# Feed-forward of a graph network: high-part products of all row blocks ahead of the low-part ones, and an earlier split of the next input

**Profile.** How to read it: one execution, slowest core, us unless ns; L and a number is a source line. 1 busy time by engine, 2 the same in 40 slices (tenths; PEclk the granted TensorE clock), 3 DMA queues, 4 the chain that set the end, 5 groups by cost and what they waited for, 6 DMA issues and landing times.

```text
span 5354.7 us, 106404 instructions
## 1 busy us (share of the span) xinstructions
PE 3918.5 (73%) x27129; PEld 3087.0 (58%) x27129; DVE 4035.5 (75%) x19356; ACT 1597.6 (30%) x3181; POOL 3570.6 (67%) x3629
## 2 busy tenths in 40 slices
PE   5567777777777777775777777777777777588887
PEld 4455555555555555554555555555555555477776
DVE  5667777777777777766888888888888888556656
ACT  2323323323333333322222222222222222233333
POOL 0077777777777777767777777777777777244453
PEclk8778888887887888886777777777777777799898
DMA  4444444444444444434555555555555555222332
GB/s 129 116 120 124 121 123 123 121 124 122 122 123 123 122 123 123 122 101 125 140 143 143 140 142 144 138 144 143 140 143 143 139 143 141 75 67 61 77 77 54
DMA packets 424028, 648.49 MB, mean 121 GB/s; under 512 B 134116, under 2 KB 314236, under 8 KB 423667
## 3 DMA queue, kind: packets, MB, share of 16 engines
q0 software_dynamic: 162816, 458.71, 33.4%
q1 hardware_dynamic: 260887, 186.89, 12.7%
HBM read 562.02 MB, written 84.24 MB: 121 GB/s over the span
## 4 chain that ended last, share of the span: by engine, by line
POOL 49%; issue 30%; DVE 9%; PE 6%; DMA 4%; ACT 1%; SPq 1%; DVEq 0%; POOLq 0%; ACTq 0%
POOL G L576 44%; POOL hid_lo L603 4%; PE p_acc L756 3%; DMA G<-table,src_w 2%; DMA xg<-in_x 1%; DVE G L1363 1%; ACT hs L944 1%; DVE x L1231 1%; POOL x_lo L598 1%; DVE rs L1145 1%; PE p_st L683 1%; DMA src_w<-spad 1%; DVE onehot_b L1161 1%; PE p_st L837 0%; PE p_rows L723 0%
## 5 line engine op out<-in xcount | busy, mean ns | idle before, releaser
L576 POOL DMA_INDIRECT G<-table,src_w x3392 | 3226.8, 951 | 1318.8 <-issue 1267.5
L756 PE MATMUL p_acc<-G,onehot 128*128 128x265 f32 x6784 | 2196.3, 486 | 119.5 <-DVE G L1363 110.9
L756 PEld LDWEIGHTS p_acc<-G,onehot 128*128 128x128 f32 x6784 | 1604.4, 245 | 497.9 <-DVE G L1363 117.2
L1363 DVE TENSOR_TENSOR G<-G,p_h 128x512 f32<-128x512 f32 x1696 | 1086.3, 677 | 16.4 <-DVE x L1231 10.5
L1161 DVE TENSOR_SCALAR onehot_b<-node_iota_b,dloc 128x128 bf16<-128x128 bf16 x3392 | 740.1, 260 | 0.1
L683 PE MATMUL p_st<-ident_b,onehot_b 128*128 128x128 bf16 x3392 | 307.3, 243 | 516.2 <-DVE onehot_b L1161 516.2
L927 ACT COPY hT<-p_xt 128x256 f32<-128x256 f32 x212 | 78.9, 372 | 1880.1 <-PE p_xt L707 1880.1
L683 PEld LDWEIGHTS p_st<-ident_b,onehot_b 128*128 128x128 bf16 x3392 | 224.4, 108 | 623.2 <-issue 320.7
L903 ACT COPY onehotT<-p_st 128x1024 bf16<-128x1024 bf16 x424 | 426.8, 1007 | 372.4 <-PE p_st L683 371.0
L694 PE MATMUL p_expand<-parts_q,onehotT 128*128 128x8 bf16 x10176 | 338.2, 168 | 207.3 <-ACT onehotT L903 207.3
L694 PEld LDWEIGHTS p_expand<-parts_q,onehotT 128*128 128x128 bf16 x10176 | 313.0, 103 | 233.7 <-ACT onehotT L903 225.8
(11 more groups left out here) (246 smaller groups left out, 6617.2 us busy)
## 6 DMA issues: line engine op xcount, KB each, us to landing
G<-table,src_w POOLq DMA_INDIRECT x3392
hself<-table SPq DMA_DIRECT2D x212, 132.0 KB, 2.6
table<-hout SPq DMA_DIRECT2D x106, 132.0 KB, 2.7
x_d<-x SPq DMA_DIRECT2D x106, 128.0 KB
xn_d<-xn SPq DMA_DIRECT2D x106, 128.0 KB
xT_d<-hT SPq DMA_DIRECT2D x106, 128.0 KB, 3.6
xres<-in_x SPq DMA_DIRECT2D x105, 128.0 KB, 2.5
G<-xT_d SPq DMA_DIRECT2D x25, 500.0 KB
```

The source lines that it names most:

```text
L576: pool.indirect_dma_start(out=G[r][:, t, 0:HWX], out_offset=None, in_=tables[l], in_offset=bass.IndirectOffsetOnAxis(ap=src_w[q][:, t:t + ...
L756: m = pe.matmul(p_acc[q][:, 0:GW], onehot[q][:, t, :], G[r][:, t, :], start=(t == 0), stop=(t == T - 1))
L1363: vec.tensor_tensor(hv, hv, p_weight[:, t0:t1, :].unsqueeze(3).to_broadcast([P, 2, HEADS, C]), ALU.mult).then_inc(s["prod_ok"], 1)
```

**Old kernel.**

| What | Value |
|---|---|
| Time, median of 3 runs | 5358.56 us (5353.06 to 5360.36) |
| Profiled execution: its own time / its span | 5356.71 us / 5354.7 us |
| Granted TensorE clock, mean of the span | 0.798 |
| Feed-forward, granted clock between 4700 and 5300 us, by 100 us | 0.88 to 0.93 |
| Feed-forward, TensorE busy in the same stretches | 83.67 to 89.00% |
| `x_lo` subtractions from 4640 us on | 23, the first starts at 4671.7 us, the last at 5313.2 us |
| ScalarE idle before `x_hi` from 4640 us on, ended by a transfer | 222.0 us, 23 times |
| GpSimd `x_lo`, median of one | 2289 ns |

**Reference program.**

```python
def _L0_ffn_ref(x, Wr, br, W1, b1, W2, b2, gamma, beta):
    ...
    logits = jnp.mean(x, axis=1) @ Wr + br
    ...
    top_w, top_i = jax.lax.top_k(rw_tok, K)
    top_w = jax.nn.softmax(top_w, axis=-1)
    xf = x.reshape(N, D)
    h = jax.nn.gelu(jnp.einsum('nd,edf->enf', xf, W1) + b1[:, None, :], approximate=False)
    y = jnp.einsum('enf,efd->end', h, W2) + b2[:, None, :]
    w_dense = jnp.zeros((N, E), x.dtype).at[jnp.arange(N)[:, None], top_i].add(top_w)
    out = jnp.einsum('ne,end->nd', w_dense, y).reshape(B, S, D)
    out = _layer_norm(out + x, gamma, beta)
    return out
edge_index = jnp.stack([src, dst])
x = x + _L0_gnn_ref(_layernorm(x, axis=-1), edge_index, ...)
x = x + _L0_ffn_ref(_layernorm(x, axis=-1)[None], ...)[0]
```

**Change tried.** TensorE now runs the second layer of all four row blocks with `hid_hi` first (hidden tiles 0 to 6 of every block, then tile 7 of every block), and after that the 8 `hid_lo` products of each block. The transposed input gets semaphores of its own (`f_in`), and its load for the chunk after next is issued as soon as this chunk's `x_lo` is made, before the store; the row tiles stay behind the store. GpSimd makes the next `x_lo` ahead of the chunk's last `hid_lo` instead of behind it. The splits of the input count on `f_xhi` and `f_xlo`.

```diff
--- before.py
+++ after.py
@@ -330,6 +330,8 @@
         f_st = [sem(f"f_st{q}") for q in range(2)]
         f_hid, f_gelu, f_out, f_read, f_done, f_hi, f_lo, f_split = (sem(n) for n in (
             "f_hid", "f_gelu", "f_out", "f_read", "f_done", "f_hi", "f_lo", "f_split"))
+        f_in = [sem(f"f_in{q}") for q in range(2)]
+        f_xhi, f_xlo = sem("f_xhi"), sem("f_xlo")
 
         xrows = x.rearrange("(b p) d -> p b d", p=NBLK)
         outrows = out.rearrange("(b p) d -> p b d", p=NBLK)
@@ -522,19 +524,25 @@
                     sp.dma_start(eb1[:, k, :], fb1[bass.ds(e, 1), :].rearrange("e (t p) -> p (e t)", p=P)).then_inc(r_load, 16)
                 sp.dma_start(eb2[:, k, :], fb2[bass.ds(e, 1), :].rearrange("e n -> (e n)").partition_broadcast(NBLK)).then_inc(r_load, 16)
 
-            def load_chunk(g, q):
-                sp.dma_start(fxT[q][:], xT_d.rearrange("t p n -> p t n")[:, :, bass.ds(g * CHUNK, CHUNK)]).then_inc(f_ok[q], 16)
+            def load_turned(g, q):
+                sp.dma_start(fxT[q][:], xT_d.rearrange("t p n -> p t n")[:, :, bass.ds(g * CHUNK, CHUNK)]).then_inc(f_in[q], 16)
+
+            def load_rows(g, q):
                 move_rows(sp, xng[q], xnrows[:, bass.ds(g * GRP, GRP), :], f_ok[q])
                 move_rows(sp, fx1[q], x1rows[:, bass.ds(g * GRP, GRP), :], f_ok[q])
             for g in range(2):
-                load_chunk(g, g)
+                load_turned(g, g)
+            for g in range(2):
+                load_rows(g, g)
 
             def ffn_chunk(g, half, q):
+                if not isinstance(g, int) or g < NG - 2:
+                    sp.wait_ge(f_xlo, g + 1)
+                    load_turned(g + 2, q)
                 sp.wait_ge(f_done, g + 1)
                 move_rows(sp, outrows[:, bass.ds(g * GRP, GRP), :], xg[q], f_st[q])
                 if not isinstance(g, int) or g < NG - 2:
-                    sp.wait_ge(f_hid, g * NH + NH)
-                    load_chunk(g + 2, q)
+                    load_rows(g + 2, q)
             ch.steps(NG, 2, 3, ffn_chunk)
             sp.wait_ge(f_st[0], 32 * ((NG + 1) // 2))
             sp.wait_ge(f_st[1], 32 * (NG // 2))
@@ -594,15 +602,15 @@
             nc.gpsimd.tensor_tensor(w1_lo, eW1, w1_hi, ALU.subtract).then_inc(f_split, 1)
 
             def low_x(g, q):
-                pool.wait_ge(f_split, g * 2 + 3)
-                nc.gpsimd.tensor_tensor(x_lo, fxT[q], x_hi, ALU.subtract).then_inc(f_split, 1)
+                pool.wait_ge(f_xhi, g + 1)
+                nc.gpsimd.tensor_tensor(x_lo, fxT[q], x_hi, ALU.subtract).then_inc(f_xlo, 1)
 
             def ffn_low(g, half, q):
                 for n in range(NH):
+                    if n == NH - 1 and not (isinstance(g, int) and g == NG - 1):
+                        low_x(g + 1, 1 - q)
                     pool.wait_ge(f_hi, g * NH + (n + 1))
                     nc.gpsimd.tensor_tensor(hid_lo[:, n, :], gelu_out[:, n % 4, :], hid_hi[:, n, :], ALU.subtract).then_inc(f_lo, 1)
-                if not (isinstance(g, int) and g == NG - 1):
-                    low_x(g + 1, 1 - q)
             low_x(0, 0)
             ch.steps(NG, 2, 3, ffn_low)
 
@@ -826,7 +834,7 @@
             obank = [p_acc[0], p_xt, p_h, p_acc[1]]
 
             def ffn_chunk(g, half, q):
-                pe.wait_ge(f_split, g * 2 + 4)
+                pe.wait_ge(f_xlo, g + 1)
                 for n in range(NH):
                     c = g * NH + n
                     if not (isinstance(c, int) and c < 4):
@@ -836,19 +844,26 @@
                         for i, (w, v) in enumerate(((w1_hi, x_hi), (w1_hi, x_lo), (w1_lo, x_hi))):
                             m = pe.matmul(hbank[n % 4][:, 0:CHUNK], w[:, k, t, f], v[:, t, :], start=(t == 0 and i == 0), stop=(t == KT - 1 and i == 2))
                     m.then_inc(f_hid, 1)
+
+                def second(j, n, h, w, first=False, last=False):
+                    return pe.matmul(obank[j][0:NBLK, 0:D], h[:, n, j * NBLK:(j + 1) * NBLK], w[:, n // FT, n % FT, :], start=first, stop=last)
                 for j in range(GRP):
                     if not (isinstance(g, int) and g == 0):
                         pe.wait_ge(f_read, g * GRP + (j + 1 - GRP))
-                    cols = slice(j * NBLK, (j + 1) * NBLK)
-                    for n in range(NH):
+                    for n in range(NH - 1):
                         if j == 0:
                             pe.wait_ge(f_hi, g * NH + (n + 1))
-                        for w in (w2_hi, w2_lo):
-                            pe.matmul(obank[j][0:NBLK, 0:D], hid_hi[:, n, cols], w[:, n // FT, n % FT, :], start=(n == 0 and w is w2_hi), stop=False)
+                        second(j, n, hid_hi, w2_hi, first=(n == 0))
+                        second(j, n, hid_hi, w2_lo)
+                pe.wait_ge(f_hi, g * NH + NH)
+                for j in range(GRP):
+                    second(j, NH - 1, hid_hi, w2_hi)
+                    second(j, NH - 1, hid_hi, w2_lo)
+                for j in range(GRP):
                     for n in range(NH):
                         if j == 0:
                             pe.wait_ge(f_lo, g * NH + (n + 1))
-                        m = pe.matmul(obank[j][0:NBLK, 0:D], hid_lo[:, n, cols], w2_hi[:, n // FT, n % FT, :], start=False, stop=(n == NH - 1))
+                        m = second(j, n, hid_lo, w2_hi, last=(n == NH - 1))
                     m.then_inc(f_out, 1)
             ch.steps(NG, 2, 3, ffn_chunk)
 
@@ -1014,6 +1029,12 @@
                 act.wait_ge(f_gelu, g * NH + (n + 1))
                 nc.scalar.copy(hid_hi[:, n, :], gelu_out[:, n % 4, :]).then_inc(f_hi, 1)
 
+            def high_x(g, half, q):
+                act.wait_ge(f_in[q], half * 16 + 16)
+                if not (isinstance(g, int) and g == 0):
+                    act.wait_ge(f_hid, g * NH)
+                nc.scalar.copy(x_hi, fxT[q]).then_inc(f_xhi, 1)
+
             def ffn_chunk(g, half, q):
                 for n in range(NH):
                     c = g * NH + n
@@ -1028,14 +1049,8 @@
                         high(g, n - 1)
                 high(g, NH - 1)
                 if not (isinstance(g, int) and g == NG - 1):
-                    act.wait_ge(f_hid, g * NH + NH)
-                    high_x(half + q, 1 - q)
-
-            def high_x(half, q):
-                act.wait_ge(f_ok[q], half * 80 + 80)
-                nc.scalar.copy(x_hi, fxT[q]).then_inc(f_split, 1)
-            act.wait_ge(f_split, 2)
-            high_x(0, 0)
+                    high_x(g + 1, half + q, 1 - q)
+            high_x(0, 0, 0)
             ch.steps(NG, 2, 3, ffn_chunk)
 
 
@@ -1550,7 +1565,7 @@
             obank = [p_acc[0], p_xt, p_h, p_acc[1]]
 
             def ffn_chunk(g, half, q):
-                dve.wait_ge(f_ok[q], half * 80 + 80)
+                dve.wait_ge(f_ok[q], half * 64 + 64)
                 if not (isinstance(g, int) and g < 2):
                     dve.wait_ge(f_st[q], half * 32)
                 y = xg[q]
```

**Predicted.** The prediction took TensorE with holes as the feed-forward bound and VectorE as the next limit. Shortening the period from 29.16 to 23.2 us over 24 chunks takes off 143 us, giving 5216 us, range 5186 to 5268 us.

**Outcome.** Change in run time: -3.0%.

The changed kernel took 5195.59 us (median of 4 runs, 5195.4 to 5197.27) against 5358.73 us before: a ratio of 0.9698, 95% interval 0.9681 to 0.9715, or 163 us less. The profiled execution's span is 5193.6 us.

A forecast was written before the change was run, and what follows sets the result against it.

The forecast's parts named there:

- the input no longer queues behind the row tiles and the previous output: Feed-forward input load: freed from that queue, the turned input can be split by ScalarE and GpSimd during the second layer.
- TensorE's work: Feed-forward chunk: 48 first-layer products, 10.9 us, and 96 second-layer products, 11.4 us, together 22.3 us of the 29.16 us period.
- 4.2 us a chunk of waits: TensorE in the feed-forward stage: 102 us of waits in all for low parts of input and hidden tile.
- products at half rate: TensorE after such waits: products run at about half rate for some microseconds, most of the 6.9 us beyond the waits.
- the two waits: TensorE's waits for the next input's low part, 66.3 us, and the hidden tile's low parts, 35.5 us; the change removes both causes.
- The sum: Feed-forward stage: 24 x (29.16 - 23.2) = 143 us off the end, with the tail after the last chunk hardly changed.
- the next limit: VectorE in each chunk: 17.4 us normalization and next preload plus 5.6 us for four row blocks, 23.0 us; period near 23.2 us.
- The strongest way to no gain: GpSimd and VectorE slow each other, the last low part comes late, the period stays 29 us or more: 5365 us.

**Why the prediction was right.**

The prediction was 5216 us, faster, with 5186 to 5268 us; measured were 5195.6 us.

**The main cause.** Before, a chunk's input was loaded only after the store of the chunk two before it, and so hung on VectorE's end of that chunk. The load, the split, TensorE's two layers and VectorE's normalization made one loop of 58.07 us for two chunks, 29 us a chunk, while TensorE had 22.3 us of work. The main cause is neither the order of the products nor the place of the split, which the title names, but the earlier load: the transposed input is loaded on a semaphore of its own, ahead of that store. This load alone, in the old order, took 5228.2 us against 5357.5 us: 129 us of the 163 us (the median of five executions; one of them took 5289 us, which would be 68 us).

The loop is made longer rather than cut. The prediction said that the input no longer queues behind the row tiles and the previous output; in the trace it still stands behind a store, that of one chunk earlier, and the row tiles issued after it, so the loop now spans three chunks and has room. The room is small: the input landed about 1 us before its split began. Nor was it tried apart what the place in the queue and what the semaphore brings (before, the split began 10.05 us after the load's issue, when all five transfers of the group had landed; afterwards 7.6 us).

**The order of TensorE's products** brings the other 33 us (5228.2 to 5195.1 us at the same place of the split), and only behind the load: without it, the new order took 5356.55 us, a ratio of 0.9997. The wait for the hidden low part went from 35.5 us to none, and that for the input from 66.3 to 137.6 us, since VectorE, handed its four banks late and together, ended no earlier and the loop stayed at 58.05 us. By the one execution of the load alone that took 5289 us the order would bring 94 us and not 33 us, so the shares of the two parts hold for the commoner time only.

**The place of the next input's split**, the third part, is worth nothing: put back, 5195.09 us.

**Step by step.** The prediction put TensorE's work at 22.3 us a chunk from the distance of its products: measured 22.29 us, at a granted clock of 1.00. It counted 4.2 us a chunk of waits and put the other 2.6 us down to products at half rate behind them. That holds: between the first and the last split of the input, TensorE was busy for 24.92 us a chunk before, 2.6 us more than its 22.29 us of work, and the first-layer products that follow a wait went from 451 to 388 ns on average, and the second block's from 342 to 280 ns, when the waits were gone. The Trainium skill, "TensorE: Matmul & The Clock Gate", in the section on the HAM clock gate, says that the low clock is the default state and that activity releases it; the traces agree, with 0.91 as the granted clock between 4700 and 5100 us before, when TensorE was 85% busy, and 1.00 after, when it was busy throughout.

It listed the two waits side by side, as if each could be taken away by itself. The sum came out right because the change mends both, but the step is wrong for the parts: taking away the 35.5 us of waiting for the hidden low part alone was worth nothing.

**The term that was mis-sized** is the next limit. The prediction let VectorE set a period of 23.2 us, from 17.4 us of normalization and 5.6 us for four banks in a stretch where GpSimd was active. TensorE sets it, with 22.29 us a chunk and no wait: with one wide operation of VectorE left out the time was 5193.98 us, no more than 2 us less where VectorE as the limit asked for 29 us less, and with 16 of TensorE's 144 products a chunk left out it fell by 28 us. The 0.9 us too much in each of 24 chunks makes 22 us, about the 20 us by which 5216 us missed. The prediction named the wrong engine as the next limit; that the number came so near is luck, since the two periods, 23.2 and 22.29 us, happen to lie close together. VectorE's work has no one price: it depends on where it falls beside GpSimd's. In the changed kernel the small operations of the square root fall into GpSimd's busy stretch and wait there, while the wide ones come in its pause at full speed (gamma 1.22 us instead of 2.25 us). With those 16 products left out VectorE ran at 21.2 us a chunk, so that is at most its price in this position (the waiting beside GpSimd is in it), 1.8 us under the 23.0 us of the prediction; the time then was 5167.95 us and not the 5150 us that TensorE's savings alone would give.

VectorE's distance behind TensorE doesn't grow either, as it would if VectorE were the slower and held nobody up. In the changed kernel, block 0's last products and VectorE's addition of that bank, in two chunks 13 apart:

```profile
4771.28 1.11 PE L849 MATMUL p_acc<-onehot,hid_lo 128*125 128x256 f32 x8
...
5061.01 1.11 PE L849 MATMUL p_acc<-onehot,hid_lo 128*125 128x256 f32 x8
```

```profile
4777.19 0.42 DVE L1576 TENSOR_TENSOR xg<-p_acc,xg 125x256 f32<-125x256 f32 x1 [0.16 <-DVE xg L1573]
...
5066.88 0.42 DVE L1576 TENSOR_TENSOR xg<-p_acc,xg 125x256 f32<-125x256 f32 x1
```

The addition starts 4.80 us behind the end of the products in the first and 4.76 us in the second.

**The strongest way to no gain** in the prediction, a last low part that comes too late behind the input's split, did not happen: it ends 1.2 us before the first low-part product begins.

**What stays open**: the early load alone took 5223 to 5229 us four times and 5289 us in both executions that left a trace; whether tracing has a part in that was not tried. In the traced ones VectorE's wide operations overlap GpSimd's (gamma 2.25 us), and TensorE waited 51.4 us for the hidden low part. That the shorter time is the other position of VectorE beside GpSimd is likely but was not seen, and so what the 33 us of the order consist of was not traced at that time.

**What to carry to other kernels.**

When an engine waits for an input at every second chunk of a double-buffered loop, follow the load back to what lets it be issued; a load that only needs a free buffer should not stand behind a store in the same queue or share a semaphore with operands that are needed later (the runs changed both at once). Then read from the trace of the new kernel when the load is issued: here it still stands behind an earlier store. Waits on one engine are not additive: as long as a loop through other engines sets the period, a wait removed elsewhere comes back at the loop's own wait, so loosen the loop first. An engine that never waits is not thereby the limit, for its busy time can hold waiting for another engine: with one of VectorE's wide operations left out, neither the time nor VectorE's busy time fell. Leave a little of an engine's work out and see whether the time moves.

**What the runs showed of the hardware.**

A VectorE operation on 125 x 4 numbers that takes 0.16 us elsewhere took 2.27 us when it started at 5011.75 us, just behind the start of a GpSimd subtraction (5011.66 us, 2.34 us long), and it ended with it, at 5014.02 and 5014.00 us. The Trainium skill, "SBUF — State Buffer", in "SBUF: two separate sides", calls the port pair that the two engines share an exclusive lock, held for the whole instruction of whoever comes first; the trace agrees, since the two ended within 0.02 us of each other. What was not expected is how much the position matters: the same VectorE work took 21.2 us a chunk with its wide operations in GpSimd's pause, and they alone took 5.41, 2.25 and 3.36 us instead of 1.38, 1.22 and 1.22 us when they fell into GpSimd's busy stretch. GpSimd pays as well: the input's low part took 2.34 us in the changed kernel and 3.3 us in the run with the early load alone, where VectorE's wide operations ran beside it.
